# A fused attention and expert block on one core: constants, statistics and loads of x moved within the first twelve steps

## The diff under test

The output bias (step 3), the last part of the masks (step 4) and the late constants (step 5) stand on VectorE right behind the score addition instead of behind the keys. The statistics of tiles 4 to 11 run in steps 1 to 4 ahead of the keys (before: tiles 4 to 7 in step 2 and two tiles in each of steps 3 to 8, behind them), those of tiles 12 to 21 in steps 7 to 11 and the rest one tile a step in steps 12 to 21. The load of x tiles 8 to 31 was one transfer; it is now one of four tiles, and five of four tiles each behind the biases 4 to 8, on one semaphore which the statistics of tile 12 await whole. The loads of `b1rows` and `b2rows` are counted on the semaphore of the other constants.

```diff
-        N_EARLY, N_LATE = 6, 5
+        N_EARLY, N_LATE = 6, 7
...
-            sp.dma_start(x_all[:, 8:, :], x_t[:, 8:, :]).then_inc(s("ld_x8"), 16)
+            sp.dma_start(x_all[:, 8:12, :], x_t[:, 8:12, :]).then_inc(s("ld_x8"), 16)
...
                 load_bias(p, p % 2)
                 if p + 2 < NP:
                     load_context(p + 2, (p + 2) % VB)
+                if 4 <= p < 9:
+                    sp.dma_start(x_all[:, 4 * p - 4:4 * p, :], x_t[:, 4 * p - 4:4 * p, :]).then_inc(s("ld_x16"), 16)
                 if 0 <= p - 6 < 2 * NE:
                     load_expert(p - 6)
...
-            act.dma_start(b1rows[:, :], b1).then_inc(s("ld_late"), 16)
-            act.dma_start(b2rows[:, :], b2).then_inc(s("ld_late"), 16)
+            later(b1rows[:, :], b1)
+            later(b2rows[:, :], b2)
...
-                    dve.wait_ge(s("ld_late"), 32)
+                    dve.wait_ge(s("ld_setup"), 16 * N_LATE)
...
                                            op0=ALU.mult, op1=ALU.add).then_inc(s("score_set"), 1)
+                if n == 3:
+                    output_bias()
+                if n == 4:
+                    mask_keys(3)
+                if n == 5:
+                    late_constants()
...
                     v.tensor_tensor(seen[:, 1 - b], seen[:, b], onehot[:, b], ALU.add).then_inc(s("seen_set"), 1)
+                if 1 <= n < 5:
+                    token_statistics(2 * n + 2, 2 * n + 4)
                 if live(n):
...
                         dve.wait_ge(s({0: "ld_x0", 4: "ld_x", 8: "ld_x8"}[p]), 16)
+                    if p == 12:
+                        dve.wait_ge(s("ld_x16"), 16 * 5)
...
-                if n == 2:
-                    token_statistics(4, 8)
-                if 3 <= n < 9:
-                    token_statistics(2 * n + 2, 2 * n + 4)
-                if 9 <= n < 21:
-                    token_statistics(n + 11, n + 12)
+                if 7 <= n < 12:
+                    token_statistics(2 * n - 2, 2 * n)
+                if 12 <= n < 22:
+                    token_statistics(n + 10, n + 11)
                 if n == 2:
                     count_keys()
-                if n in (0, 2, 4):
+                if n in (0, 2):
                     mask_keys(n // 2 + 1)
-                if n == 3:
-                    output_bias()
-                if n == 5:
-                    late_constants()
```

More of the change, by code:

```diff
@@ L288, in tile_of @@
             return t[:, p, :] if isinstance(p, int) else t[:, bass.ds(p, 1), :].rearrange("p a e -> p (a e)")
-        for name in ("ld_pads ld_early ld_setup ld_late ld_w ld_x0 ld_x ld_x8 ld_ew bias0 bias1 fill fill_pool").split():
+        for name in ("ld_pads ld_early ld_setup ld_x16 ld_w ld_x0 ld_x ld_x8 ld_ew bias0 bias1 fill fill_pool").split():
             s(name)
         N_CONSTS = 11
-        N_EARLY, N_LATE = 6, 5
+        N_EARLY, N_LATE = 6, 7
         for b in range(VB):
```

## What the kernel has to compute

```python
# x, ctx: (64, 64, 128); bias: (64, 16, 64, 64); H = 16 heads of D = 8; 8 experts of 512
q = (layernorm(x) @ Wq.T + bq) ; k = (ctx @ Wk.T + bk) ; v = (ctx @ Wv.T + bv)   # per head
scores = q @ k.T * D ** -0.5 + attn_mask            # attn_mask: (64, 64), the same for all
scores = where(pad, -inf, scores) + bias + bias
x = x + tanh(g_x) * ((softmax(scores) @ v) @ Wo.T + bo)
h = layernorm(x)
e = argmax(h @ Wr.T + br)                           # one expert for each token
x = x + tanh(g_f) * (relu(h @ W1[e].T + b1[e]) @ W2[e].T + b2[e])
```

## Where the time went without the edit

| what | value |
|---|---|
| median of 3 runs | 331.0 us (330.18 to 332.11) |
| the profiled execution's own time | 333.29 us |
| its span | 331.7 us |
| mean granted TensorE clock | 0.952 of full |
| busy, share of the span: PE, DVE, POOL, ACT | 90%, 81%, 64%, 57% |
| the chain that ended last: PE, DVE, POOL | 77%, 8%, 6% |

### Its profile

One profiled execution on the slowest core, in us unless ns is written; L12 is line 12 of the kernel. 1 busy time (PEld: TensorE's weight loads), 2 busy tenths in 40 slices (PEclk: granted clock), 3 DMA queues, 4 the chain that ended last, 5 costly groups with the idle time before them and its releaser, 6 DMA issues.

```text
span 331.7 us, 11573 instructions
## 1 busy us (share of the span) xinstructions
PE 297.2 (90%) x3635; PEld 232.1 (70%) x3635; DVE 268.9 (81%) x848; ACT 189.4 (57%) x615; POOL 211.7 (64%) x352
## 2 busy tenths in 40 slices
PE   1689797999999999999999999787699999999990
PEld 0445465778777777777777776666589999998980
DVE  6458899899999999999999999788567777777750
ACT  0635354777787878777787775664244444444420
POOL 7538435668888788888888878566214444444442
PEclk9999787999999999999999999995779999999997
DMA  5998755696889786976758572000312222222200
GB/s 150 170 154 228 109 105 104 106 167 122 155 164 174 147 167 141 176 132 121 121 102 139 86 128 39 17 19 28 101 52 62 72 64 65 65 60 73 59 17 0
DMA packets 89417, 34.50 MB, mean 104 GB/s; under 512 B 70600, under 2 KB 86362, under 8 KB 89360
## 3 DMA queue, kind: packets, MB, share of 16 engines
q1 hardware_dynamic: 85152, 28.43, 46.8%
q0 software_dynamic: 2336, 4.47, 4.7%
q10 hardware_dynamic: 1872, 0.87, 1.1%
HBM read 28.80 MB, written 5.41 MB: 103 GB/s over the span
## 4 chain that ended last, share of the span: by engine, by line
PE 77%; DVE 8%; POOL 6%; issue 4%; DMA 1%; POOLq 1%; ACT 1%; SPq 0%; DVEq 0%
PE bank L1366 13%; PE score_ps L1115 11%; PE scoreT_ps L1183 8%; PE bank L1124 5%; PE bank L1234 4%; PE scoreT_ps L1185 4%; PE bank L1169 2%; PE bank L1240 2%; PE bank L1235 2%; PE bank L1201 2%; PE bank L1139 2%; PE bank L1155 2%; PE bank L1364 2%; PE scoreT_ps L1351 2%; DVE score L830 1%
## 5 line engine op out<-in xcount | busy, mean ns | idle before, releaser
L481 POOL TENSOR_TENSOR bias_m<-bias_in,ffn_tiles 128x1024 f32<-128x1024 f32 x32 | 75.6, 2363 | 5.9 <-DMA bias_in<-in_fside_Bx16xSxS_dram 5.2
L522 POOL DMA_INDIRECT out_dram<-ffn_tiles,tile_in x39 | 37.9, 972 | 52.5 <-DVE ffn_tiles L1078 50.0
L1115 PE MATMUL score_ps<-kblk,qT 32*64 32x256 f32 x512 | 46.0, 431 | 6.4 <-DVE score L830 5.8
L1183 PE MATMUL scoreT_ps<-ident,score 128*128 128x128 f32 x256 | 48.9, 285 | 0.4 <-issue 0.4
L1185 PE MATMUL scoreT_ps<-maxT,pick 128*128 128x128 bf16 x256 | 46.5, 222 | 0.0
L1366 PE MATMUL bank<-w2T,ffn_tiles 128*128 x312 | 45.5, 289 | 0.0
L470 POOL DMA_INDIRECT routed_rows<-row_out,dest x32 | 33.1, 1034 | 18.1 <-issue 14.0
L626 ACT ACTIVATE probT<-scoreT_ps 128x1024 f32<-128x1024 f32 x32 | 32.8, 1024 | 17.2 <-PE scoreT_ps L1185 17.2
L1183 PEld LDWEIGHTS scoreT_ps<-ident,score 128*128 128x128 f32 x256 | 36.7, 144 | 4.6 <-issue 0.7
L1366 PEld LDWEIGHTS bank<-w2T,ffn_tiles 128*128 128x128 f32 x312 | 38.1, 192 | 2.7
L830 DVE SCALAR_TENSOR_TENSOR score<-bias_m,score_ps 128x1024 f32<-128x1024 f32 x32 | 38.7, 1208 | 0.1
(11 more groups left out here) (214 smaller groups left out, 798.8 us busy)
## 6 DMA issues: line engine op xcount, KB each, us to landing
bias_in<-in_fside_Bx16xSxS_dram SPq DMA_DIRECT2D x64, 256.0 KB, 4.6
tile_in<-routed_rows SPq DMA_DIRECT2D x39, 68.0 KB, 1.9
ctx_in<-in_ctx_dram SPq DMA_DIRECT2D x32, 64.0 KB, 4.3
w1raw<-in_L_ffn_W_dram SPq DMA_DIRECT2D x8, 256.0 KB, 4.2
w2raw<-in_L_ffn_W_dram SPq DMA_DIRECT2D x8, 256.0 KB, 4.0
out_dram<-ffn_tiles,tile_in POOLq DMA_INDIRECT x39, 2.3
x_all<-in_x_dram SPq DMA_DIRECT2D x2, 256.0 KB, 5.0
ffn_tiles<-in_mask_BxS_bf_dram ACTq DMA_DIRECT2D x1, 512.0 KB, 5.7
```

The lines of the kernel that those rows point to most:

```text
L481: nc.gpsimd.tensor_tensor(bias_m[:, b], bias_in[:, b], masks[:, p:p + 1, :].to_broadcast([P, H, T]), ALU.add).then_inc(s("bias_masked"), 1)
L522: nc.gpsimd.indirect_dma_start(out=out_rows, out_offset=bass.IndirectOffsetOnAxis(ap=tile_in[:, buf, W_ID:W_ID + 1].bitcast(U32), axis=0), ...
L1115: last = mm(score_ps[tok, odd, G * low:G * low + G, :], qT[r, b, tok], kblk[r, b, :, tok], start=True, stop=True)
L1183: mm(o, score[:, b, 2 * r:2 * r + 2, :].rearrange("p h s -> p (h s)"), ident[:], is_transpose=True, start=True, stop=False, skip_group_che ...
```

## Forecast, written ahead of the run

VectorE was taken to bound steps 1 to 8, with TensorE busy without a gap from about 60 us. Minus 1 us of gain plus 1.5 us of loss gave 331.6 us, range 329.0 to 334.0 us.

## On the chip

New time over old: 1.0127, so slower.

The changed kernel takes 335.46 us (median, 334.2 to 336.32), the kernel before 331.14 us (330.18 to 332.11): 1.0127 times as long, with a 95% interval of 1.0083 to 1.0171. It is slower, by a little over 1%, and lies above the forecast of 331.6 us and its range of 329.0 to 334.0 us.

What follows compares the result with a forecast made beforehand.

Steps and rivals of the forecast that it cites:

- VectorE bounds steps 2 to 6: Steps 1 to 8: VectorE bounds the kernel, busy 9.8 of 10 us between 40 and 50 us, while TensorE waits.
- constants moved into its idle time save time: Steps 3 and 4: idle time ahead of the keys, 1.28 us in step 3 and about as much in 4, is won.
- 1 us of gain is left at step 6: Step 6: score addition could begin 3 us earlier; after the wait for tiles 4 and 5, about 1 us is left.
- the score addition of step 2 slips by 2.4 us: Steps 1 and 2: x of tiles 4 and 5 lands at about 20.3 us, keys begin at 17.43; slip some 2.4 us.
- the last part of x comes too late for tile 12: Step 7: last part, issued at 61.28 us, lands about 2.5 us after the statistics want it; TensorE loses 1 us.
- The slack of 1.5 us: Step 7: TensorE has some 1.5 us of slack against the late last part of x, so it loses 1 us.
- the sum: Whole kernel: minus 1 us at step 6 plus 1.5 us from step 7 and the doubled statistics, so 331.6 us.
- the doubled statistics of steps 9 to 11: Steps 9 to 11: the doubled statistics let VectorE recover slowly, costing another 0.5 us.
- The way to the other side: Steps 3 to 6: TensorE, with fewer gaps, holds full clock, 3 us are won, waits hide in slack: 328.8 us.

## Afterwards

### Why the prediction was wrong

The main cause of the slowdown is one wait. In step 7 of the attention stage VectorE wants tile 12 of x, but awaits all five parts of tiles 12 to 31, and the last part is issued only behind bias tile 8, at 58.99 us, and lands at 63.5 us. With each part awaited by itself, and nothing else changed, the kernel took 330.38 us instead of 335.46: the wait costs 5.1 us. The rest of the change is worth about 0.9 us of gain against the 331.27 us that the kernel before took beside it. Below, the start of a step is the start of VectorE's score addition, with which each step begins.

- That VectorE bounds steps 2 to 6 and that constants moved into its idle time save time: right. The constants moved alone, with loads and statistics as before, gave 329.48 us, 1.8 us under the kernel before. That 1 us of gain is left at step 6 of the whole change: the 0.9 us of the medians agree, but the traces show 3.1 us there (51.81 to 48.68 us). Two traced executions of the kernel before are some 2 us above its median, so how much a usual execution wins at step 6 stays open, and that the term of 1 us came out may be luck.
- That the statistics of tiles 4 and 5 in step 1 await x, so that the score addition of step 2 slips by 2.4 us: right in kind, 1.9 us in size (20.05 to 21.96 us). With these statistics in step 2, on top of the parts awaited apart, the median fell by another 1.0 us, with overlapping intervals.
- That the last part of x comes too late for tile 12: right in kind. That it comes about 2.5 us late and costs TensorE 1 us: this is the step that failed. VectorE waits 4.49 us, and TensorE loses 4.3 us. By the forecast's own figures (issue at 61.28, 4 us to land, wanted at 62.40 us) it would have been 2.9 us late. Both moments were taken from the kernel before and not moved with the change: in the changed kernel VectorE is there at 59.03 us, 3.4 us earlier, and the issue at 58.99 us, only 2.3 us earlier; landing took 4.5 us. What VectorE had won before step 7 became waiting time there. Some of the 3.4 us may belong to the traced execution of the kernel before, which is 2 us above its median.
- The slack of 1.5 us was right: TensorE idled 3.01 of the 4.49 us. What the sum left out is the clock. Behind the gap the granted clock fell from 1.00 to 0.50 (1.2 of 2.4 GHz; 0.69 from 66 to 68 us, 0.50 from 68 to 70 us, 0.96 from 70 to 72 us). Against the kernel with the parts awaited apart, TensorE's first score matmuls behind the gap stand 3.00 us later (65.50 against 62.50 us) and those behind the stretch at half clock 4.33 us later (72.57 against 68.24 us): 3.0 us of idle time and 1.3 us of slow matmuls. With the parts awaited apart the clock stays at 1.00 from 58 to 72 us.
- The Trainium skill, "TensorE: Matmul & The Clock Gate", section "Part 1: The HAM clock gate", says that the gate passes half or all of the pulses by how busy TensorE has lately been. This trace agrees: 1.00 in the busy stretch before, 0.50 from 68 to 70 us, behind 3.01 us without work.
- That the doubled statistics of steps 9 to 11 (two tiles a step instead of one) cost 0.5 us: wrong. With the parts awaited apart they are still doubled, and from the start of step 8 to that of step 13 it is 28.98 us (59.65 to 88.63) against 28.94 before (63.01 to 91.95).
- The way to the other side, in which TensorE keeps its full clock, 3 us are won and the waits hide in slack, fails by the same numbers: the slack hides 1.48 of the 4.49 us.

The issue of the last part moved less than VectorE did because of the loads ahead of it. In the kernel before, these are issued as follows:

```profile
59.22 1.32 SPq L318 DMA_DIRECT2D bias_in<-in_fside_Bx16xSxS_dram  x2
60.58 0.66 SPq L309 DMA_DIRECT2D ctx_in<-in_ctx_dram  x1
```

In the changed kernel the load of bias tile 8, which awaits GpSimd's masking of bias tile 6 (53.69 to 56.06 us), is issued at 56.08 us, 3.1 us earlier, but the issue of the context load behind it takes 1.51 us instead of 0.66.

Nearly all that was lost in step 7 stayed lost, since TensorE is busy almost without a gap from there to the end of the attention stage: the last score addition of that stage stands 4.1 us later than with the parts awaited apart (208.60 against 204.50 us), and the first matmul of the expert loop 4.7 us later (241.51 against 236.83 us). So 0.6 us came in the planning stage, and the two traces part by another 0.9 us behind the start of the loop (spans of 333.7 and 328.1 us). TensorE ran at 0.50 of its clock until 246 us in the changed kernel and was back at 1.00 from 242 us on with the parts awaited apart; no run tells whether this part follows from the wait.

### What to carry to other kernels

A wait that counts several transfers lasts until the last of them, and SyncE reaches that last one only behind all that it awaits ahead of it in its program order (here at 58.99 us, behind bias tile 8): work out the issue of the last part, not of the first, against the moment the consumer arrives after the speed-up. Either each part that is wanted early gets its own count (semaphores whose first use is provably over can be taken again) or the last part moves ahead of that wait; here the one gave 330.38 us and the other 330.17. The Trainium skill, "DMA: Bandwidth & Descriptors", section "Queues, rings and completion order", says that completion is not first in, first out for one issuing engine. If so, a joint count that is not yet full does not tell which part has landed; no run here shows transfers that complete out of order.

### What the runs showed of the hardware

The eight 256 KB transfers of x landed 3.0 to 6.3 us after their issue in the changed kernel; what the difference hangs on was not tried. The single large load of the kernel before landed 9.2 us after its issue, in time, in one trace; in another it took 11.5 us and held VectorE for 3.38 us.

Single instructions of VectorE take far longer than their kind, and at another place from kernel to kernel: a conversion of 128x128 took 1.99 us in the first trace of the kernel before and 0.22 us in the changed kernel, where a 128x64 scaling took 1.79 us instead of 0.16 a little earlier; likewise 2.35 us for a 128x8 scaling before, 0.16 us after, where the first of the late constants took 1.76 us. Some 2 us of this kind in steps 2 to 3 and again in step 5 stood in each of these two traces, wherever the constants stood. In a second trace of the kernel before the long scaling stood where it had (2.35 us), but the conversion took 0.19 us. Its cause was not tried.
